# Matrix products of a constant tile with itself in TensorE's waits of a four-layer network

## What was changed

A helper `keep_clock` issues `count` products of a 128x128 float32 constant (`ident` or `ones`) with itself into a part of a PSUM bank that no one reads before it is written again. It is called at two dozen places of TensorE's program, most of them just ahead of a wait, with counts from 2 to 20; some are in loops, so that about 225 such products run. In both routers' fronts, and in that of the last layer, they stand behind a group's transposes, as `fill`. Two waits change their order among their neighbours so that the products come behind them (in `pairs` and in `v_tensor`). Nothing else is changed.

```diff
...
+def keep_clock(pe, bank, count, tile=None):
+    tile = ones if tile is None else tile
+    for _ in range(count):
+        pe.matmul(ps[:, bank, 0:P], tile[:, :], tile[:, :], start=True, stop=True)
 def xt_tensor(pe):
...
     pe.wait_ge(s["ident"], 1)
+    keep_clock(pe, 2, 5, ident)
     for g in range(G):
...
     pe.transpose(ps[0:C, 1, 3 * C:3 * C + K0], cent_raw[:, :], ident[0:K0, 0:K0]).then_inc(s_t[0], 1)
+    keep_clock(pe, 2, 6, ident)
...
             pe.wait_ge(*m["c0_sub"](g))
+        keep_clock(pe, 6, 2, ident)
         pe.wait_ge(*m["c0_cv"](g + 1))
...
             logits_t(g)
+        if g == G:
+            keep_clock(pe, 1, 8)
         if g >= 1:
             pool_up(g - 1)
+            if g == G - 1:
+                keep_clock(pe, 1, 3)
             features(g - 1)
...
     fc_tensor(pe)
+    keep_clock(pe, 1, 4)
     pe.wait_ge(*m["u_sq"](1))
...
     last.then_inc(m["u_n2"].sem, 1)
+    keep_clock(pe, 1, 3)
     pe.wait_ge(*m["u_inv"](1))
...
     last.then_inc(m["u_tot"].sem, 1)
+    keep_clock(pe, 1, 4)
     pe.wait_ge(*m["u_upn"](1))
...
-        pe.wait_ge(*m["f_xu"](g + 1))
-        pe.wait_ge(*m["f_xd"](g + 1))
         if g >= 2:
...
         elif g == 0:
+            pe.wait_ge(*m["x1"](G - 1))
+            keep_clock(pe, 0, 11)
             pe.wait_ge(*m["x1"](G))
             pe.wait_ge(*m["t_h"](G))
+        if g >= 1:
+            keep_clock(pe, g % 2, 2)
+        pe.wait_ge(*m["f_xu"](g + 1))
+        pe.wait_ge(*m["f_xd"](g + 1))
         for i in range(4):
...
         q, r = b // 2, b % 2
+        if b == 0:
+            pe.wait_ge(*m["f_h"](2 * NCHUNK))
         if b % BG == 0:
+            keep_clock(pe, 3, 6)
             if b // BG < G - 1:
...
                 pe.wait_ge(*m["v_last"](1))
-        if b == 0:
-            pe.wait_ge(*m["f_h"](2 * NCHUNK))
         for half in range(2):
...
     last.then_inc(m["v_ori_ps"].sem, 1)
+    keep_clock(pe, 3, 6)
     pe.wait_ge(*m["v_ori"](1))
...
     prep_tensor(pe)
+    keep_clock(pe, 3, 4)
     pe.wait_ge(*m["v_w"](1))
...
         router_tensor(pe, g, gw2, E1, 6, mm["lg_ps"])
-    ln_tensor(pe, mm["fs"], mm["ft_ps"], mm["ft"], then=logits)
+    def fill(pe, g):
+        keep_clock(pe, 3, 8 if g == 0 else 3)
+    pe.wait_ge(*m["x3"](2))
+    keep_clock(pe, 3, 18)
+    ln_tensor(pe, mm["fs"], mm["ft_ps"], mm["ft"], then=logits, fill=fill)
     def hidden(i, e):
...
+        if g == G - 1:
+            keep_clock(pe, 0, 8)
         pe.wait_ge(*m["d_qn"](g + 1))
...
                 last.then_inc(m["d_qt_ps"].sem, 1)
+    keep_clock(pe, 0, 14)
     tr(0)
...
             att(j + 1)
+        if j == 0:
+            keep_clock(pe, 0, 3)
         proj(j)
...
     mm = e2
-    ln_tensor(pe, mm["fs"], mm["ft_ps"], mm["ft"], then=lambda g: router_tensor(pe, g, gw2_6, E2, 7, mm["lg_ps"]), fill=bias_tensor)
+    def fill(pe, g):
+        bias_tensor(pe, g)
+        if g:
+            keep_clock(pe, 2, 3)
+    ln_tensor(pe, mm["fs"], mm["ft_ps"], mm["ft"], then=lambda g: router_tensor(pe, g, gw2_6, E2, 7, mm["lg_ps"]), fill=fill)
     def hidden(i, u):
...
         for p in range(PAIRS2):
+            if p == 1 and prev is None:
+                keep_clock(pe, 5, 10)
             for u in range(4 * p, 4 * p + 4):
...
+    keep_clock(pe, 4, 20)
     pe.wait_ge(*m["x7"](G))
-    ln_tensor(pe, m["i_fs"], m["i_ft_ps"], m["i_ft"])
+    ln_tensor(pe, m["i_fs"], m["i_ft_ps"], m["i_ft"], fill=lambda pe, g: keep_clock(pe, 4, 3))
     pe.wait_ge(*m["i_mean"](1))
...
     pe.matmul(ps[0:B, 3, 0:E3], ones[0:B, 0:B], im[3][:, :], start=True, stop=True).then_inc(m["i_ld_ps"].sem, 1)
+    keep_clock(pe, 4, 20)
     pe.wait_ge(*m["i_top"](1))
...
     last.then_inc(m["i_bc_ps"].sem, 1)
+    keep_clock(pe, 4, 4)
     pe.wait_ge(*m["i_ready"](1))
```

## The program it belongs to

```python
x = x + _L0_conv_ref(_ln_c(x), ...)   # 3x3 conv, softmax over 32 clusters, pooled residuals, 2 MLPs
t = t + _L0_ffn_ref(_ln_t(t), ...)    # top-512 tokens through a GELU MLP
x = x + _L1_conv_ref(_ln_c(x), ...)   # 4 wavelet means, argmax, channel gate
t = t + _L1_ffn_ref(_ln_t(t), ...)    # router, 16 SiLU experts, best 2 kept
x = x + _L2_conv_ref(_ln_c(x), ...)   # linear attention, 8 heads, depthwise keys
t = t + _L2_ffn_ref(_ln_t(t), ...)    # router, 8 GELU experts, best 2 kept
x = x + _L3_conv_ref(_ln_c(x), ...)   # 3x3 conv with int4-quantised weights
t = t + _L3_ffn_ref(_ln_t(t), ...)    # router per image, 2 of 8 experts, layernorm
```

## Baseline

| | before |
|---|---|
| time, median of 3 runs | 716.79 us |
| profiled execution: its own time / span | 718.42 us / 716.7 us |
| TensorE busy (matmul) | 600.3 us, 84% |
| VectorE / ScalarE / GpSimd busy | 63% / 51% / 36% |
| chain that ended last, by engine | PE 63%, DVE 22%, ACT 6%, issue 4%, POOL 3% |
| granted TensorE clock, mean of the span | 0.869 |

### One profiled run, no edit

The page is one execution under the profiler, slowest core; times in us unless marked ns, Lnnn a source line. Parts: engine busy times, 40 slices in busy tenths (PEclk is TensorE's granted clock), DMA queues, the critical chain, the costliest instruction groups (busy, mean ns, idle before and its releaser), DMA issues.

```text
span 716.7 us, 11369 instructions
## 1 busy us (share of the span) xinstructions
PE 600.3 (84%) x3322; PEld 386.1 (54%) x3322; DVE 450.4 (63%) x1323; ACT 366.1 (51%) x777; POOL 261.0 (36%) x349
## 2 busy tenths in 40 slices
PE   5778594658999999999978897898999999994384
PEld 3565233556555555555546676796455454463252
DVE  5543897877777787777775477475333333438566
ACT  3223495175534444444435454355667677535385
POOL 6400745160454443543453000170333333335153
PEclk9975896555999999999988899976999999995596
DMA  4800000111625252433401000020422322100001
GB/s 107 155 6 1 2 0 1 29 32 38 146 59 123 62 113 64 107 70 86 90 0 38 1 0 1 1 50 1 125 59 59 87 61 59 30 2 0 0 2 59
DMA packets 24529, 34.57 MB, mean 48 GB/s; under 512 B 10984, under 2 KB 20224, under 8 KB 22368
## 3 DMA queue, kind: packets, MB, share of 16 engines
q1 hardware_dynamic: 24480, 33.95, 20.5%
HBM read 32.50 MB, written 1.44 MB: 47 GB/s over the span
## 4 chain that ended last, share of the span: by engine, by line
PE 63%; DVE 22%; ACT 6%; issue 4%; POOL 3%; DVEq 1%; DMA 0%; ACTq 0%; POOLq 0%
PE ps L1779 14%; PE ps L2344 9%; PE ps L2360 8%; PE ps L1799 6%; DVE ST L484 3%; PE ps L2464 2%; PE ps L601 2%; PE ps L776 2%; PE ps L1375 1%; PE ps L1566 1%; PE ps L2737 1%; PE ps L2082 1%; PE ps L2060 1%; PE ps L2072 1%; DVE tk L1090 1%
## 5 line engine op out<-in xcount | busy, mean ns | idle before, releaser
L1477 POOL TENSOR_TENSOR out_acc<-out_acc,tok_tmp 128x512 f32<-128x512 f32 x80 | 103.7, 1297 | 215.3 <-DVE tok_tmp L1694 117.3
L1779 PE MATMUL ps<-tokT,w 128*128 128x512 f32 x512 | 136.9, 414 | 3.1 <-DVE hid_buf L1689 1.6
L1746 ACT ACTIVATE act_buf<-ps 128x512 f32<-128x512 f32 x128 | 75.9, 597 | 92.1 <-PE ps L1779 88.8
L1779 PEld LDWEIGHTS ps<-tokT,w 128*128 128x128 f32 x512 | 94.4, 193 | 52.7 <-issue 24.3
L2344 PE MATMUL ps<-tokT,w 128*128 128x512 f32 x256 | 70.7, 420 | 2.1 <-ACT hid_buf L2323 2.1
L2344 PEld LDWEIGHTS ps<-tokT,w 128*128 128x128 f32 x256 | 47.8, 197 | 29.5 <-ACT hid_buf L2323 14.2
L1689 DVE TENSOR_TENSOR hid_buf<-act_buf,ps 128x512 f32<-128x512 f32 x64 | 43.5, 686 | 20.3 <-ACT act_buf L1746 16.1
L1689 DVE TENSOR_TENSOR tok_split<-act_buf,ps 128x512 f32<-128x512 f32 x64 | 43.4, 686 | 16.0 <-ACT act_buf L1746 15.0
L529 ACT ACTIVATE U<-X,nmr,rstd 128x64 f32<-128x64 f32 x104 | 36.5, 429 | 22.9 <-POOL nmr L507 17.8
L2323 ACT ACTIVATE hid_buf<-ps,b 128x512 f32<-128x512 f32 x64 | 38.6, 683 | 17.1 <-PE ps L2344 17.1
L601 PE MATMUL ps<-ident,tok_split 128*128 128x128 f32 x128 | 27.2, 383 | 23.9 <-DVE tok_split L596 23.9
(11 more groups left out here) (471 smaller groups left out, 1133.9 us busy)
## 6 DMA issues: line engine op xcount, KB each, us to landing
disp_all<-disp_dram SPq DMA_DIRECT2D x32, 512.0 KB, 6.2
disp_all<-disp_dram SPq DMA_DIRECT2D x32, 256.0 KB, 3.9
w_raw<-in_L_ffn_w SPq DMA_DIRECT2D x4, 512.0 KB, 9.1
XIN<-in_x SPq DMA_DIRECT2D x4, 256.0 KB, 3.9
w_raw<-in_L_ffn_W SPq DMA_DIRECT2D x2, 512.0 KB, 6.1
out<-XIN SPq DMA_DIRECT2D x4, 256.0 KB, 2.2
fc_raw<-in_L_conv_upfc_w SPq DMA_DIRECT2D x1, 512.0 KB, 4.8
w<-in_L_ffn_w SPq DMA_DIRECT2D x1, 512.0 KB, 9.7
```

The source lines that it names most:

```text
L1477: pool.tensor_tensor(out_acc[:, :], out_acc[:, :], weighed[p % 2], ALU.add).then_inc(mm["acc"].sem, 1)
L1746: act.activation(act_buf[e % 2][:, :], ps[:, e % 2, :], ACT.Silu).then_inc(mm["act"].sem, 1)
L1779: last = pe.matmul(ps[:, 2 * k + e % 2, :], w12[:, part, k, EXPERT1[e], :], tokT[:, bass.ts(i, CHUNK)], start=(part == 0), stop=(part == 1))
```

## Expected

Expert stages are TensorE-bound at full clock; between them a chain alternates TensorE at clock 0.50 with VectorE and ScalarE. 717 - 22 (clock gain) + 5 (added work) = 700 us, range 685 to 713 us.

## Measured

Change in run time: -1.3%.

The changed kernel took 707.83 us (median of 6 runs, 704.68 to 710.77), beside 716.77 us for the kernel before (6 runs, 712.26 to 718.1). The ratio is 0.9873, with a 95% interval of 0.9836 to 0.9910: about 9 us, or 1.3% (0.9 to 1.6%), faster. The profiled execution is the shortest of the six, 704.68 us with a span of 702.9 us, and that of the kernel before, 718.42 us, is longer than its six timed ones; so the two traces lie 13.8 us apart, where the medians lie 8.9 us apart.

The account below looks back on a forecast made before the run.

Parts of the forecast that it names:

- The step on half-clock pieces: Between the expert stages, TensorE's short chain pieces, about 90 us, take about twice as long at clock 0.50.
- The sum, 22 us of gain less 5 us for the added work: Between the expert stages: a little over half of 39 us bought back, less delay from products outlasting waits; 700 us.
- the last transposes: At the kernel's end: they have no added products of their own, so their waits are not filled; no separate size.
- The price of one product: Added 128-column products: estimated 0.22 to 0.44 us each at full clock, 50 to 100 us for 225.
- The way to the other side: Most stretches stay at half clock, products overshoot waits by 1 to 2 us at a dozen places: about 730 us; slower by over 1%: 0.09.
- The step that the 1x1 products after the cluster normalisation would get nothing: Around 60 to 70 us: the 1x1 products have no added products of their own; no separate size.

## Afterwards

### Why the prediction was right on the sign and too large on the gain

**Main cause.** The kernel is 9 us faster (707.83 against 716.77 us) because TensorE's short pieces between the expert stages run at the full granted clock more often. From 40 to 65 us the clock was 0.57 before and 0.93 with the change, and the same float32 pair there took 0.43 and then 0.22 us. Time at half clock fell from about 188 us to 72 us in the profiles (twice the missing share of the clock times the span: 2 x 0.131 x 716.7 and 2 x 0.051 x 702.9). With the products 2 columns wide instead of 128, at the same places, in the same number and with the same order of waits, the clock was 0.86 and the kernel took 739.5 us, so products that merely stand in the waits bring nothing. The moved and added waits bring nothing either: with these waits in place and all products left out but the 22 at the end of the first convolution and in the cluster normalisation, the lead over the kernel before (how much earlier the same piece of work starts) was 6.22 us at the first layer's sum and 6.25 us at the wavelet gate's products behind the moved waits. The Trainium skill, page "TensorE: Matmul & The Clock Gate", section "What's actually happening", says "the default state is throttled, and activity releases the throttle". The rise from 0.57 to 0.93 where the products stand agrees with it; but with products 2 columns wide TensorE was busy 10.00 of 10 us from 160 to 170 us and the clock stayed at 0.50, so being busy was not enough here.

**The step on half-clock pieces: right.** The prediction took TensorE's pieces of the chain to halve where the clock rises. A float32 pair went from 0.43 to 0.22 us, and the front of the first router (a group's transposes and the router's product of the group before, in turn), up to ScalarE's next piece, from 9.28 to 6.77 us.

**The sum, 22 us of gain less 5 us for the added work: too large, and the runs measure only the difference.** The prediction put what full clock could buy on TensorE's pieces at 39 us at most, took a little over half of it, and charged 5 us for products that outlast their waits: 17 us, to 700 us (685 to 713). The kernel took 707.8 us, a gain of 9 us. The two traces lie 13.8 us apart. On the chain that ended last the added products stand with 14.2 us in the changed kernel's trace (2% of it), nearly three times the 5 us; that is only an upper limit of their cost, as some fill time that VectorE sets (1.34 us in the first router's front, where VectorE was done 0.06 us before the next transposes). So in that execution the gain ahead of this cost lay between 13.8 and 28 us, with the 22 inside, and which of the two terms was off is not settled. That the median gained 5 us less than the traces show belongs to the executions that were compared: the changed kernel's trace is its fastest execution (clock 0.949, the others 0.933 to 0.944), the other one is slower than all six timed ones. The runs show four things that held the gain down.

- Where VectorE sets the pace, the clock is worth almost nothing. From the top-k to the wavelet gate's products it took 45.68 us before and 45.37 us after, although the clock from 65 to 130 us rose from 0.76 to 0.92. Without the 51 products that raised it there, the clock was 0.74, and the kernel took 704.3 us, not more than the change's 707.8 us.
- Just ahead of the top-k, TensorE's pieces are the chain, and the products between them cost more than the clock gave back: 8.16 us before, 8.89 us with the products (2.13 us of it theirs), 8.23 us without.
- The same program doesn't hold the clock in every execution. Up to the gate's products two kernels ran the same program; in one trace the gate's clock was 0.89 and the lead there 5.57 us, in the other 0.50 and 1.17 us. In the attention, with the same code, the clock was 0.93 in two traces, 0.95, 0.97 and 1.00 in three others, and the stage gained 0, 0, 1.5, 3.2 and 6.5 us on the kernel before; these kernels differ ahead of it, so this may be their doing. The changed kernel's own times spread from 704.7 to 710.8 us. What decides it was not found.
- Some pieces got nothing: the second set of sixteen query products took 3.31 us before and after, the last transposes 1.13 us both times. The prediction had named the last transposes as pieces with no products of their own.

**The price of one product.** With the clock up, a product takes 0.22 to 0.27 us, the low end of the prediction's estimate of 0.22 to 0.44 us, and in the last router the twenty ended inside their wait. With the clock at half a product takes 0.43 to 0.48 us and the same runs of products overshoot: the narrow products cost 23 us net, and in one execution with wide ones the gate's six products took 2.86 us a group on the chain, and the lead fell by 3 us. The way to the other side that the prediction named, clock at half and products overshooting (730 us), is thus real, and the narrow products made it happen at 739.5 us.

**The step that the 1x1 products after the cluster normalisation would get nothing, having no added products of their own: wrong, for a small sum.** From the cluster vector to the first layer's sum it took 7.39 us before (61.31 to 68.70) and 6.04 us after (56.71 to 62.75). The clock, at 1.00 up to 57 us behind the 22 products ahead of them, was at 0.50 from 58 to 61 us and at 1.00 again from 61 us on, with no added product in between; 0.9 of the 1.35 us came there. Why it rose again, and not in the kernel before (0.50 from 62 to 69 us), is not shown. These 22 of 227 products alone gave 5.0 us, in their trace a lead of 6.2 us at that sum that held to the end; the other 205 alone gave 6.1 us.

**The products behind a group's transposes, in the two routers' fronts and the last layer's.** In the first router's front they shortened the chain by 2.5 us in the trace, in the second's by about 0.5 us. With all 38 of these products left out the kernel took 707.5 us, with twice as many 709.1 us, as written 707.8 us. Whether they pay in the time is not settled; more of them don't.

### What to carry to other kernels

Products without a reader pay in a wait ahead of a dense run of short TensorE pieces that itself sets the pace: 22 of them, alone, gave 5.0 us of the 8.9 us. Between such pieces they can cost more than they bring (2.13 us for 1.4 us just ahead of the top-k). Where another engine sets the pace, a higher clock bought 0.3 us of 46 us, and the products are a risk, since each one took twice as long with the clock down and then stood on the chain. Count the gain by the start of the same piece in both traces, stage by stage, not by the mean clock, and check where the traced executions lie among the timed ones.

### What the runs showed of the hardware that was not expected

A float32 product of 2 columns on a 128x128 tile took 0.43 us at half clock, hardly less than one of 128 columns (0.48 us in the gate at half clock). The weight load is the same for both, and TensorE's loads were busy 10.00 of 10 us in that stretch; that the loads set the pace is a reading of this, not tested. And the granted clock of one and the same stretch of program differed between executions (0.50 and 0.89 in the gate), with 4.4 us of lead behind it.
